# One table set for logarithm and exponential, and a differential cross attention that scores four row groups at once in all four banks

**Profiler page.** How to read it: one execution, slowest core, us unless ns; L and a number is a source line. 1 busy time by engine, 2 the same in 40 slices (tenths; PEclk the granted TensorE clock), 3 DMA queues, 4 the chain that set the end, 5 groups by cost and what they waited for, 6 DMA issues and landing times. The chain is left out here.

```text
span 2317.3 us, 31149 instructions
## 1 busy us (share of the span) xinstructions
PE 1874.7 (81%) x11250; PEld 1074.1 (46%) x11250; DVE 1637.3 (71%) x3694; ACT 1048.1 (45%) x1706; POOL 620.0 (27%) x532
## 2 busy tenths in 40 slices
PE   4788888879888989999997668678976676689974
PEld 2444554536363333577776646555532232243432
DVE  6666847666678878744537896984379979994656
ACT  1226656474743553743434434442264355426552
POOL 0002424242332010100003544620136635731000
PEclk8888998989897786999998888776687797889975
DMA  4001213040302000000000000000000000000000
GB/s 171 1 0 41 65 29 77 9 97 2 89 17 95 1 1 1 1 23 1 1 1 10 1 1 1 1 1 1 1 0 1 1 0 0 1 1 1 1 1 19
DMA packets 19223, 44.31 MB, mean 19 GB/s; under 512 B 5323, under 2 KB 7935, under 8 KB 18047
## 3 DMA queue, kind: packets, MB, share of 16 engines
q1 hardware_dynamic: 19071, 42.33, 6.5%
HBM read 17.15 MB, written 1.05 MB: 8 GB/s over the span
## 5 line engine op out<-in xcount | busy, mean ns | idle before, releaser
L2374 PE MATMUL lane_banks<-l_attn_lane_hc,base 128*128 128x512 f32 x256 | 161.2, 743 | 91.6 <-DVE l_attn_lane_hc L2514 91.2
L2456 POOL TENSOR_TENSOR l_attn_lane_u<-l_attn_lane_xp,l_attn_lane_bn 128x512 f32<-128x512 f32 x128 | 189.6, 1510 | 123.9 <-ACT l_attn_lane_bn L2427 107.2
L604 POOL TENSOR_SCALAR lane_next_rstd<-lane_next_mv 128x4 f32<-128x4 f32 x48 | 11.9, 248 | 699.7 <-DVE lane_next_mv L581 699.7
L2505 DVE TENSOR_TENSOR_SCAN l_attn_lane_h<-l_attn_lane_da,l_attn_lane_u 128x512 f32<-128x512 f32 x128 | 193.7, 1558 | 1.1 <-ACT l_attn_lane_da L2435 0.8
L1728 ACT ACTIVATE l_ffn_lane_hT<-lane_banks,weights 128x512 f32<-128x512 f32 x128 | 87.9, 687 | 145.1 <-PE lane_banks L1682 144.5
L1774 DVE SCALAR_TENSOR_TENSOR l_ffn_lane_eo<-lane_banks,l_ffn_lane_sel,l_ffn_lane_eo 128x128 f32<-128x128 f32 x224 | 63.0, 343 | 101.4 <-PE lane_banks L1704 100.9
L2374 PEld LDWEIGHTS lane_banks<-l_attn_lane_hc,base 128*128 128x128 f32 x256 | 56.8, 238 | 162.5 <-DVE l_attn_lane_hc L2514 127.5
L1526 ACT ACTIVATE l_attn_lane_ex<-lane_banks 128x512 f32<-128x512 f32 x160 | 84.1, 668 | 97.2 <-PE lane_banks L1440 96.5
L1704 PEld LDWEIGHTS lane_banks<-weights,l_ffn_lane_hT 128*128 128x128 f32 x1024 | 119.8, 192 | 15.9 <-issue 12.2
L1704 PE MATMUL lane_banks<-weights,l_ffn_lane_hT 128*128 128x128 f32 x1024 | 122.8, 276 | 0.9 <-DVE l_ffn_lane_eo L1774 0.9
L591 DVE TENSOR_SCALAR lane_rows<-x,lane_next_mv,lane_next_rstd 128x128 f32<-128x128 f32 x192 | 76.0, 465 | 38.8 <-POOL lane_next_rstd L605 38.6
(11 more groups left out here) (528 smaller groups left out, 4719.6 us busy)
## 6 DMA issues: line engine op xcount, KB each, us to landing
f_attn_lane_vb<-f_attn_lane_work SPq DMA_DIRECT2D x192, 64.0 KB, 2.0
weights<-packed SPq DMA_DIRECT2D x1, 4564.5 KB, 13.5
f_attn_lane_work<-f_attn_lane_work SPq DMA_DIRECT2D x64, 64.0 KB, 2.0
f_attn_lane_vb<-f_attn_lane_va SPq DMA_DIRECT2D x8, 512.0 KB, 4.6
f_attn_lane_vb<-f_attn_lane_va SPq DMA_DIRECT2D x8, 384.0 KB, 5.9
weights<-packed SPq DMA_DIRECT2D x1, 2320.0 KB, 9.7
weights<-packed SPq DMA_DIRECT2D x1, 2091.0 KB, 14.1
weights<-packed SPq DMA_DIRECT2D x1, 1263.0 KB, 5.4
```

The source lines that it names most:

```text
L2374: pe.matmul(ps(2 + c), w("ident"), hc[:, c, :], start=(n == 1), stop=(n == NS)).then_inc(*s.up("state_added"))
L2456: g.tensor_tensor(u[:, i % 3, :], dtx[:, c, :], bn[:, n % 2, :], ALU.mult).then_inc(*s.up("u_ready"))
L2505: v.tensor_tensor_scan(h[:, c, :], da[:, i % 3, :], u[:, i % 3, :], 0.0, ALU.mult, ALU.add).then_inc(*s.up("scanned"))
```

**Timings so far.**

| what | value |
| --- | --- |
| time, median of 3 runs (lowest to highest) | 2312.99 us (2310.97 to 2317.59) |
| the profiled execution: its own time, its span | 2319.51 us, 2317.3 us |
| TensorE busy in the span | 1874.7 us (81%) |
| VectorE busy | 1637.3 us (71%) |
| ScalarE busy | 1048.1 us (45%) |
| GpSimd busy | 620.0 us (27%) |
| 204 to 246 us, local attention, norms of the first two rows | TensorE 33.83, VectorE 25.41, ScalarE 34.48, GpSimd 17.92 us |
| 1700 to 1800 us, level 3 scan | TensorE 66.86, VectorE 93.56, ScalarE 54.66, GpSimd 59.70 us |
| 2084 to 2135 us, keyed part of the first two rows | TensorE 50.49, VectorE 23.45, ScalarE 33.44, GpSimd 1.27 us |
| granted TensorE clock, 2084 to 2135 us (share of full) | 1.00 |

**Reference program.**

```python
# level 0, feed-forward part: local attention whose q and k are normed (two layers)
def l2norm(t):
    return t / jnp.clip(jnp.linalg.norm(t, axis=-1, keepdims=True), 1e-12)

# level 3, self attention: a state-space scan
dt = jax.nn.softplus(jnp.einsum('blr,re->ble', dt_r, dt_proj_w) + dt_proj_b)
A = -jnp.exp(A_log)
def step(h, inp):
    x_t, dt_t, B_t, C_t = inp
    dA = jnp.exp(dt_t[..., None] * A)
    h = dA * h + dt_t[..., None] * B_t[:, None, :] * x_t[..., None]
    ...

# level 3, cross attention: 16 heads of 8 features, each in two halves of 4
logits_1 = jnp.einsum('bhtd,bhsd->bhts', q1, k1) * SCALING
logits_2 = jnp.einsum('bhtd,bhsd->bhts', q2, k2) * SCALING
a1 = jax.nn.softmax(logits_1, axis=-1)
a2 = jax.nn.softmax(logits_2, axis=-1)
diff_weights = a1 - lam * a2
attn_output = jnp.einsum('bhts,bhsd->bhtd', diff_weights, v)
```

**Patch.** In `f0_attn` and `l3_attn` the table set `natural_log_exp_and_others` is named ahead of the first logarithm, and ahead of the exponential that precedes the logarithm. In `l3_xattn` the fills go in pairs `k`: for each half, the keyed products of all four row groups go to banks 0 to 3 at once, with two exponentials of two banks each; then both values go to banks 0 and 1 and both turned outputs to banks 2 and 3. The buffer `ex` keeps its size and is now indexed by half and row group. The next pair starts when the copies and the outputs of this pair have been read.

```diff
         for n in range(C):
+            if n == 1:
+                act.preload_act_table_set("natural_log_exp_and_others")
             if n >= 1:
                 yield from log(n - 1)
...
         st.wait()
+        act.preload_act_table_set("natural_log_exp_and_others")
         for c in range(C):
             act.activation(e[:, c, :], e[:, c, :], ACT.Exp, scale=-1.0).then_inc(*s.up("e_ready"))
...
-    ex = sb("ex", [S2, 4, 2, T])
+    ex = sb("ex", [S2, 2, R, T])
...
-        def keyed(g):
-            i, e, a, _ = fill(g // 2)
-            yield
-            if g == 0:
+        def keyed(k, half):
+            i, a = k // 2, k % 2
+            yield
+            if k == 0 and half == 0:
                 pe.wait_ge(*s.at("maxima_ready", 2))
+            elif half == 0:
+                pe.wait_ge(*s.at("oS_ready", 2 * k))
+                pe.wait_ge(*s.at("cat_ready", 2 * k))
             else:
-                pe.wait_ge(*s.at("exp_done", g))
-            for b in range(2):
-                last = pe.matmul(ps(b)[0:S2, :], km[group[2 * e + b], i, 2 * a + g % 2, :], ops[group[2 * e + b], i, :], start=True, stop=True)
+                pe.wait_ge(*s.at("exp_done", 4 * k + 2))
+            for r in range(R):
+                last = pe.matmul(ps(r)[0:S2, :], km[group[r], i, 2 * a + half, :], ops[group[r], i, :], start=True, stop=True)
             last.then_inc(*s.up("keyed_in_psum"))
...
-        for n in range(FILLS + 1):
-            if n < FILLS:
-                yield from keyed(2 * n)
-            if n >= 1:
-                yield from apply(n - 1)
-            if n < FILLS:
-                yield from keyed(2 * n + 1)
-            if n >= 1:
-                yield from heads(n - 1)
-        yield from norm.tensor(pe, ps(3), norm.to_come)
+        for k in range(FILLS // 2):
+            yield from keyed(k, 0)
+            yield from keyed(k, 1)
+            for e in range(2):
+                yield from apply(k, e)
+            for e in range(2):
+                if e == 0:
+                    yield
+                    pe.wait_ge(*s.at("exp_done", 4 * k + 4))
+                yield from heads(2 * k + e)
+        yield
+        pe.wait_ge(*s.at("cat_ready", FILLS - 1))
+        yield from norm.tensor(pe, ps(2), norm.to_come)
...
-        for g in range(2 * FILLS):
-            yield
-            act.wait_ge(*s.at("keyed_in_psum", g + 1))
-            if g >= 4 and g % 2 == 0:
-                act.wait_ge(*s.at("applied", g // 2 - 1))
-            act.activation(ex[:, g % 4, :, :], banks(0, 2)[0:S2, :, :], ACT.Exp, scale=scale).then_inc(*s.up("exp_done"))
-            if g % 2 == 0 and g >= 2:
-                yield from copy_out(g // 2 - 1)
-        yield from copy_out(FILLS - 1)
+        for k in range(FILLS // 2):
+            for half in range(2):
+                for e in range(2):
+                    yield
+                    act.wait_ge(*s.at("keyed_in_psum", 2 * k + half + 1))
+                    act.activation(ex[:, half, 2 * e:2 * e + 2, :], banks(2 * e, 2)[0:S2, :, :], ACT.Exp, scale=scale).then_inc(*s.up("exp_done"))
+            for e in range(2):
+                yield from copy_out(2 * k + e)
```

More of the change, by code:

```diff
@@ L2554, in fill @@
     def fill(n):
-        i, e, a = n // 4, n // 2 % 2, n % 2
-        return i, e, a, 8 * i + 4 * e + a
+        i, a, e = n // 4, n // 2 % 2, n % 2
+        return i, a, e, 8 * i + 4 * e + a
     def tensor(pe):
@@ L2590, in tensor, with apply @@
             last.then_inc(*s.up("maxima_in_psum"))
-        def keyed(g):
-            i, e, a, _ = fill(g // 2)
+        def keyed(k, half):
+            i, a = k // 2, k % 2
             yield
-            if g == 0:
+            if k == 0 and half == 0:
                 pe.wait_ge(*s.at("maxima_ready", 2))
-            else:
-                pe.wait_ge(*s.at("exp_done", g))
-            for b in range(2):
-                last = pe.matmul(ps(b)[0:S2, :], km[group[2 * e + b], i, 2 * a + g % 2, :], ops[group[2 * e + b], i, :], start=True, stop=True)
+            elif half == 0:
+                pe.wait_ge(*s.at("oS_ready", 2 * k))
+                pe.wait_ge(*s.at("cat_ready", 2 * k))
+            else:
+                pe.wait_ge(*s.at("exp_done", 4 * k + 2))
+            for r in range(R):
+                last = pe.matmul(ps(r)[0:S2, :], km[group[r], i, 2 * a + half, :], ops[group[r], i, :], start=True, stop=True)
             last.then_inc(*s.up("keyed_in_psum"))
-        def apply(n):
-            h = fill(n)[3]
+        def apply(k, e):
+            h = 8 * (k // 2) + 4 * e + k % 2
             yield
-            pe.wait_ge(*s.at("exp_done", 2 * n + 2))
-            if n >= 1:
-                pe.wait_ge(*s.at("oS_ready", n))
+            pe.wait_ge(*s.at("exp_done", 4 * k + 3 + e))
             for b in range(2):
                 for half in range(2):
-                    last = pe.matmul(ps(3)[group[2 * b + half], :], va[:, half, h + 2 * b, :], ex[:, (2 * n + half) % 4, b, :],
-                                     start=True, stop=True)
+                    last = pe.matmul(ps(e)[group[2 * b + half], :], va[:, half, h + 2 * b, :], ex[:, half, 2 * e + b, :], start=True, stop=True)
             last.then_inc(*s.up("applied"))
@@ L2619, in heads @@
             pe.wait_ge(*s.at("oS_ready", n + 1))
-            if n >= 1:
-                pe.wait_ge(*s.at("cat_ready", n))
             for t in range(NT):
-                last = pe.transpose(ps(2)[:, tile(t)], oS[:, n % 2, tile(t)], w("ident"))
+                last = pe.transpose(ps(2 + n % 2)[:, tile(t)], oS[:, n % 2, tile(t)], w("ident"))
             last.then_inc(*s.up("heads_in_psum"))
-        for n in range(FILLS + 1):
-            if n < FILLS:
-                yield from keyed(2 * n)
-            if n >= 1:
-                yield from apply(n - 1)
-            if n < FILLS:
-                yield from keyed(2 * n + 1)
-            if n >= 1:
-                yield from heads(n - 1)
-        yield from norm.tensor(pe, ps(3), norm.to_come)
+        for k in range(FILLS // 2):
[11 more added lines that the diff above has]
+        yield from norm.tensor(pe, ps(2), norm.to_come)
         yield
@@ L2662, in copy_out @@
                 act.wait_ge(*s.at("heads_in_psum", n - 1))
-            act.activation(oS[:, n % 2, :], ps(3), ACT.Copy).then_inc(*s.up("oS_ready"))
-        for g in range(2 * FILLS):
-            yield
-            act.wait_ge(*s.at("keyed_in_psum", g + 1))
-            if g >= 4 and g % 2 == 0:
-                act.wait_ge(*s.at("applied", g // 2 - 1))
-            act.activation(ex[:, g % 4, :, :], banks(0, 2)[0:S2, :, :], ACT.Exp, scale=scale).then_inc(*s.up("exp_done"))
-            if g % 2 == 0 and g >= 2:
-                yield from copy_out(g // 2 - 1)
-        yield from copy_out(FILLS - 1)
-        yield from norm.scalar(act, ps(3), norm.to_come)
+            act.activation(oS[:, n % 2, :], ps(n % 2), ACT.Copy).then_inc(*s.up("oS_ready"))
+        for k in range(FILLS // 2):
[6 more added lines that the diff above has]
+                yield from copy_out(2 * k + e)
+        yield from norm.scalar(act, ps(2), norm.to_come)
         yield
@@ L2723, in vector @@
             v.wait_ge(*s.at("heads_in_psum", n + 1))
-            got = ps(2).rearrange("p (n f) -> p n f", f=32)
+            got = ps(2 + n % 2).rearrange("p (n f) -> p n f", f=32)
             st.link(v.reciprocal(rden[:, :], got[:, :, 8]))
@@ L3049, in transpose, with preload_act_table_set @@
         return self.work(0.06 + 0.0009 * width(out))
+    def preload_act_table_set(self, name):
+        self.log.append(("work", 0.0))
     def activation(self, out, in_, func, bias=0.0, scale=1.0, accum_out=None):
```

**Outcome.** New time over old: 0.9912, so faster.

The kernel after takes 2297.68 us, the kernel before 2320.2 us, each the median of 13 executions (the 2312.99 us told above is that of the first three of these); the ratio is 0.9912, 95% interval 0.9892 to 0.9932, so some 20 us faster. The forecast was 2285 us, 28 us faster.

What follows compares the result with a forecast made beforehand. The prediction took ScalarE to bound the local attention from its first exponential on, VectorE's scan most of the state-space stage, and TensorE's products and the lanes' serial loops the cross attention: 2313 - 22 - 4 - 2 = 2285 us, range 2264 to 2303.

Steps and rivals of the forecast that it cites:

- The table set in the local attention: Level 0 local attention: at least 25 loads or 32 us of ScalarE go, two thirds of it counted: 22 us gained.
- The keyed cross attention: Level 3 keyed cross attention: four row groups at once shorten TensorE's products, but each lane's loop turns serial; 2 us gained.
- The scan stage: Level 3 state-space stage: fewer loads shorten only the head of each pass, as VectorE's scan bounds most; 4 us gained.
- The way to slower: Lanes' loops fall into step, 4 us more per fill pair in 8 places, missing loads become TensorE waits; about 2330 us; slower 0.04.

**Why the prediction was nearly right, and where its terms were off.**

**The sum.** Forecast were 2285 us, in a range of 2264 to 2303 us; measured were 2297.68 us. Direction and range held. Of the 28 us forecast, 20 us came (ratio 0.9912 to the kernel before), and none of the three terms had the right size: the first was twice what came, the second a third of it, the third did not show. That the sum came so near is in part luck, as these misses cancel in part.

**The table set in the local attention, forecast at 22 us: the term that failed.** The count was right: 33 loads became 8, 32 us of ScalarE. That ScalarE, from the first exponential on, sets the end of the part in which q and k are normed was half of the truth. A second engine stood close behind it: SyncE, which issues four row shifts per chunk of q and k at 0.59 us each, 256 in the stage, 158 us in all. In the first layer of the first pair of rows its queue paused for 2.0 us of the 40.1 us from its second chunk to its last in the kernel before, and for 0.9 us of 39.7 us in the kernel after; the last shift was issued 51.6 us after the stage's start before and 51.3 us after, while ScalarE's last exponential of the norms came 8.6 us earlier against the same start. With the table set alone the kernel gained 11 us (ratio 0.9952, interval 0.9929 to 0.9976). With each shift sent as two transfers of 64 rows, the same bytes, and no table set, it gained next to nothing (0.9989, interval 0.9973 to 1.0005). With both it gained 35 us (0.9849, interval 0.9826 to 0.9873), so that the set was then worth 33 us, the whole time of the loads that it saves. That is the main cause of the measured outcome, a gain of 11 us in place of 22 us from this part: the two limits stood side by side, and taking one away uncovered the other. The prediction named the row shifts among the things that would be uncovered, but charged a third of the ScalarE time to all of them together, without a row of that queue.

The Trainium skill, page "Perfetto Trace Analysis", section "What 'DMA-bound' means", names this limit: if the track of the issuing engine is solid with transfers, the limit is that engine's sequencer, and what the profile shows there is descriptors being made and not data being moved. This trace agrees: the queue was all but solid while the transfers filled 0.39 of the DMA engines in the same stretch, and halving the number of transfers at equal bytes lifted the limit.

A rival fell: that VectorE's scaling of the normed chunks hid the gain. With 40 of 512 columns scaled, the set was worth 11.8 us of the stage, where it is worth 11.4 us with the scaling whole.

**The keyed cross attention, forecast at 2 us.** With the new cross attention alone the kernel gained 7 us (ratio 0.997, interval 0.9948 to 0.9992). The mechanism was right where both lanes are in the loop: TensorE's keyed time fell from 65.8 to 37.5 us, and two exponentials still take 3.19 us, where they took 3.22 us, since a lane now waits for itself; its loop over two fills, estimated at 10 us, takes 12.8 us. What was missed is how far the lanes stand apart. Before, they finished their second rows 28.3 us apart, with the new cross attention 20.0 us: the leading lane as late as before, the trailing lane 9.4 us sooner after the last scan. In the kernel before, one gap of 7.7 us between two of the trailing lane's last exponentials held two table loads and the other lane's feed-forward gate; with the change the exponentials are over before that gate begins. How much of the gain this gap is was not isolated. From the first exponential to the last the kernel after is 10.7 us shorter, of which the part after the last exponential gave 2.5 us back.

**The scan stage, forecast at 4 us.** Nothing of it shows: from the first scan to the last are 352.6 us before and 353.4 us after. Of 23 loads in that stage 19 are left, since the sigmoids of the other lane take the set away again between one lane's exponentials. This part was not run by itself; 20 us less 11 and 7 leave 2 us for it, which the intervals do not tell from zero. Behind the stage the profiled kernel after even lost time: the first exponential of the cross attention came 23.9 us after the last scan, where it came 20.0 us before and 20.1 us with the new cross attention alone. In the 12 us after that scan TensorE's granted clock was 0.54, where it was 0.86 in both others. Whether the change brings that or this one execution had it is not known.

**The way to slower.** That the lanes' loops would fall into step and cost 4 us more per pair of fills did not happen; with both lanes in it the loop kept its pace, 3.19 us per two exponentials against 3.22 us.

**What to carry to other kernels.**

Before saved time of one engine is counted, look at every queue that runs through the same stretch, those that only issue transfers too: a queue without gaps is a second limit, even if the transfers themselves leave the DMA engines mostly idle. When a change takes work from a bound engine and gains a third of it, remove the next candidate both with and without the change; only the two together show that they stood side by side. In a kernel of two lanes, price a loop once for both lanes in it and once for a lane alone, and look at what the other lane sends to the same engine at its end.

**What the runs showed of the hardware that was not expected.**

A transfer within SBUF was issued by SyncE in 0.590 us for 32 rows of 2 KB and in 0.596 us for 64 such rows, and landed a median of 2.0 us and 2.3 us after the start of its issue: here the number of transfers counted, and their size hardly.

A table load costs 1.283 us in every row seen, and the activation after it starts at once where its input is there (load at 220.46 us, activation at 221.75 us in the kernel before). The Trainium skill, page "ScalarE: Activation LUTs", section "What ACT_TABLE_LOAD costs", gives the same 1283 ns and adds about 1380 ns for a drain at every switch to a different set; in this trace no drain stands in the way, as the activation ahead of that load started at 219.76 us, took 0.69 us and ended where the load began.

The same stretch of the level 2 feed-forward part took 96.3 to 96.4 us in six profiled executions and 87.2 to 87.3 us in two. With TensorE busy all the time in both windows shown above, the granted clock was 0.50 (the lower of its two levels, 1.2 GHz) in one and 0.81 on the mean in the other; in the stretch before it TensorE had been busy for 14.76 us of 19 us in both. A difference of 9 us between two single executions of this kernel can be this alone.
